# Preparation, slots and a rolled loop: an attention and ternary FFN layer with its twenty steps written out

### What is the reference?

```python
def attention(h):
    c_q, c_kv = h @ W_DQ + b_DQ, h @ W_DKV + b_DKV            # 32 latent columns each
    q = concat([heads(c_q @ W_UQ + b_UQ), heads(c_q @ W_QR + b_QR)])
    k = concat([heads(c_kv @ W_UK + b_UK), h @ W_KR + b_KR])  # the 32 rotary columns are shared by the heads
    v = heads(c_kv @ W_UV + b_UV)
    attn = softmax(q @ k.T / sqrt(160))
    return (attn @ v) @ W_O + b_O
def quantize(W):
    return clip(round(W / (mean(abs(W)) + 1e-5)), -1, 1)
x = x + attention(layernorm(x))
h = layernorm(x)
x = x + relu(h @ quantize(W1).T + b1) @ quantize(W2).T + b2
```

### What was edited?

All 20 steps are written out, so that every wait has a constant. Most tasks move to other slots; LEAD is 6. The products are issued in pairs of two key tiles, two pairs a group of heads, the second right behind the row sums. Transposing, scaling and rounding W1 and W2 move from step -1 to step 0, their loading to step -1. The mask rows of KS are written by VectorE and ScalarE where eight transfers wrote them. Batch 1 is loaded and normalized in step -2. ScalarE issues half of the first key transfers and the loads of the K weights; TensorE starts with 12 small matmuls (WARM = 12). GpSimd does the small arithmetic of the normalization that VectorE did.

```diff
-TASKS_A = {1: "G1", 3: "V", 9: "X0", 11: "X1", 13: "K", 16: "G0", 18: "GB", 30: "R"}
-TASKS_F = {0: "H4", 2: "H5", 4: "H6", 6: "H7", 8: "O0", 10: "O1", 12: "Y0", 14: "Y1", 16: "Y2", 18: "Y3",
-           20: "T0", 22: "T1", 24: "H0", 26: "H1", 28: "H2", 30: "H3"}
-LEAD = 4
-V_AT = {"LT1": (1, 0), "rec1": (1, 1), "H4": (2, 0), "back1": (2, 0), "un1": (2, 1), "G1": (3, 0),
-        "ln stats a": (3, 1), "H5": (4, 0), "ln stats b": (4, 1), "H6": (6, 0), "ln nmr": (7, 0), "H7": (8, 0),
-        "O0": (9, 0), "O1": (11, 0), "ln2 stats": (12, 1), "Y0": (13, 1), "K": (14, 0), "Y1": (15, 0),
-        "ln2 nmr": (15, 1), "LT0": (17, 0), "G0": (17, 0), "rec0": (17, 1), "Y2": (17, 1), "back0": (18, 0),
-        "un0": (18, 1), "GB": (19, 0), "Y3": (19, 1), "T0": (21, 0), "T1": (23, 0), "H0": (26, 0), "H1": (28, 0),
-        "H2": (30, 0), "H3": (31, 1)}
-S_AT = {"ln a": 7, "ln b": 8, "ln2 a": 17, "ln2 b": 18}
-G_AT = {"pow": 6, "pow2": 14, "b2": 19, "battn": 29, "H4": 3, "H5": 5, "H6": 7, "H7": 9, "H0": 27, "H1": 29, "H2": 31,
+TASKS_A = {0: "G1", 5: "V", 9: "X0", 11: "X1", 13: "K", 15: "GB", 18: "G0", 29: "R"}
+TASKS_F = {2: "H4", 4: "H5", 5: "H6", 6: "H7", 10: "O0", 12: "O1", 14: "Y0", 17: "Y1", 18: "Y2", 20: "Y3", 21: "T0",
+           23: "T1", 24: "H0", 25: "H1", 27: "H2", 31: "H3"}
+PAIR_AT, SUMS_AT = 8, 16
+S_LATE = {"O0": 1, "O1": 1, "Y3": 1, "V": 1, "H7": 1, "R": 1}
+LEAD = 6
+V_AT = {"G1": (0, 0), "LT1": (0, 0), "rec1": (1, 0), "back1": (1, 0), "un1": (3, 0), "H4": (3, 1),
+        "ln stats a": (3, 1), "ln stats b": (3, 1), "H5": (4, 0), "H6": (6, 0), "O0": (11, 0), "H7": (11, 1),
+        "O1": (12, 1), "K": (14, 1), "ln2 stats": (15, 0), "Y0": (16, 0), "LT0": (16, 1), "GB": (16, 1),
+        "rec0": (17, 0), "back0": (17, 0), "Y1": (18, 0), "Y2": (18, 1), "G0": (19, 0), "Y3": (20, 1), "un0": (21, 0),
+        "T0": (21, 1), "T1": (23, 1), "H0": (23, 1), "H1": (25, 1), "H2": (31, 0), "H3": (31, 1)}
+S_AT = {"ln a": 6, "ln b": 7, "ln2 a": 16, "ln2 b": 19}
+G_AT = {"battn": 0, "H4": 0, "pow": 3, "H5": 4, "H6": 7, "H7": 9, "pow2": 18, "b2": 20, "H0": 28, "H1": 28, "H2": 29,
         "H3": 31}
...
         def steps(eng, body):
-            for s in (-2, -1, 0, 1):
-                body(Step(s, NB))
-            with eng.Fori(1, NB // 2 - 1) as pair:
-                body(Step(pair * 2, NB, 0))
-                body(Step(pair * 2 + 1, NB, 1))
-            for s in range(NB - 2, NB + 2):
+            for s in range(-2, NB + 2):
                 body(Step(s, NB))
...
-            at = loads(w_k)
-            for j, (w, b) in enumerate(((W_DQ, b_DQ), (W_DQ, b_DQ), (W_DKV, b_DKV), (W_KR, b_KR))):
-                at(wk[:, :, j * DC:(j + 1) * DC], w.rearrange("(k p) c -> p k c", p=P))
-                at(bkc[j * DC:(j + 1) * DC, :], b.rearrange("(c a) -> c a", a=1))
-            at = loads(w_f1)
-            at(w1n, W1.rearrange("(n p) d -> p n d", p=P))
-            sp.wait_ge(mask_made, 1)
-            for i in range(2):
-                for t in range(NT):
-                    sp.dma_start(KS[i][KM:KS_ROWS, :, t * P:(t + 1) * P].bitcast(F32), onehot).then_inc(mask_in, 16)
-            at = loads(w_f2)
-            at(w2n, W2.rearrange("(n p) f -> p n f", p=P))
...
+                if not st.full and s == -2:
+                    sp.wait_ge(ga_full, a_index(st, "X1") + 1)
+                    sp.dma_start(xln[:, :, :], x[1].rearrange("(t p) d -> p t d", p=P)).then_inc(x_in, 16)
+                elif st.a and not (not st.full and s == -1):
                     sp.wait_ge(ga_full, a_index(before(st), "X1") + 1)
                     sp.dma_start(xln[:, :, :],
                                  x[bass.ds(s + 2, 1)].rearrange("a (t p) d -> p (a t) d", p=P)).then_inc(x_in, 16)
                     p = 1 - st.par
                     sp.wait_ge(ga_free, a_index(st, "G1") + 1)
+                    key_rows(p, 1)
+                    keys(p, 1, st.full or s > -1)
                     sp.dma_start(CQS[p][0:3 * DC, :].bitcast(F32), CQX[p][0:3 * DC, :].bitcast(F32)).then_inc(cqs_in, 16)
-                    sp.wait_ge(g_sent, (s + 2) * 16)
-                    key_rows(p, 1)
-                    keys(p, 1)
-                if st.ffn:
-                    send(st, 0)
-                    send(st, 1)
-                if st.a:
-                    sp.wait_ge(ga_free, a_index(st, "G0") + 1)
-                    keys(st.par, 0)
-                if st.ffn:
-                    send(st, 2)
+                if not st.full and s == -1:
+                    at = loads(w_f)
+                    at(w1n.rearrange("p (n d) -> p n d", n=NF), W1.rearrange("(n p) d -> p n d", p=P))
+                    for i in range(KD):
+                        at(w2n[i], W2[i * P:(i + 1) * P, :])
                 if st.a:
                     made, read = a_index(st, "GB") + 1, (s + 1) * N_KS * 16
                     sp.wait_ge(ga_free, made)
                     wait(sp, ks_in[1], read)
                     sp.dma_start(gscr[st.par].rearrange("a h s -> h a s"), grow[:, :, :].bitcast(F32)).then_inc(g_sent, 16)
                 if st.ffn:
-                    send(st, 3)
+                    send(st, 0)
+                if st.a:
+                    sp.wait_ge(ga_free, a_index(st, "G0") + 1)
+                    keys(st.par, 0, st.full or s > -1)
+                    sp.wait_ge(g_sent, (s + 3) * 16)
+                    if not st.full and s < 0:
+                        sp.wait_ge(mask_done[st.par], 1)
+                    key_rows(st.par, 0)
+                if st.ffn:
+                    for t in range(1, NT):
...
+            def norm(which, b):
+                pool.wait_ge(mv_done[which], b + 1)
+                g.tensor_tensor(vareps[:, which, :], mv[:, which, :, 1], epsc[:, :], ALU.add).then_inc(ve_done[which], 1)
+                g.tensor_tensor(negmean[:, which, :], mv[:, which, :, 0], negone[:, :], ALU.mult)
+                pool.wait_ge(ve_done[which], b + 1)
+                g.tensor_tensor(rstd[:, which, :], vareps[:, which, :], neghalf[:, :], ALU.pow).then_inc(rs_done[which], 1)
+                pool.wait_ge(rs_done[which], b + 1)
+                g.tensor_tensor(nmr[:, which, :], negmean[:, which, :], rstd[:, which, :],
+                                ALU.mult).then_inc(nm_done[which], 1)
...
+            def inner_weights(n):
                 if n == 0:
...
+                    act.wait_ge(w_f, 16 * N_F)
+                    a.activation(hh[:, 0:4, :].rearrange("p f s -> p (f s)"), w1n, ACT.Abs,
+                                 accum_out=gsum[:, 0:1]).then_inc(abs_done, 1)
...
+                i = n // 2 - 7
+                if n % 2 == 1 and 0 <= i < 8:
+                    act.wait_ge(turn_full, i + 1)
...
+                    a.activation(dst, GF[:, :], ACT.Identity, bias=negmagic).then_inc(turn_done, 1)
...
+            def first_keys(st, task, p):
+                gr = int(task[1])
+                act.wait_ge(ga_free, a_index(st, task) + 1)
+                for j in range(2, G):
+                    for k in range(3):
+                        act.dma_start(KS[p][k * DC:(k + 1) * DC, gr * G + j, :].bitcast(F32),
+                                      gst[j * DC:(j + 1) * DC, k % 2, :].bitcast(F32)).then_inc(ks_in[gr], 16)
...
+                        if not st.full and s == -2 and task == "G0":
+                            output_weights(0)
+                            dve.wait_ge(x_in, 32)
+                            ln_stats(xln, 0, 1, range(NT), True)
...
+                for i in range(WARM):
+                    mm(GF[:, 0:P], ident[:, :], ident[:, :], start=True, stop=True)
...
-                    if n == 0 and st.out:
-                        sums(s - 1, 1)
-                    if n == 16 and st.sm:
-                        sums(s, 0)
-                    if n == 1 and st.out:
-                        product(s - 1, 1 - st.par, 1, NT - 1)
-                    if n >= 5 and n % 4 == 1 and st.sm:
-                        product(s, st.par, (n - 5) // 16, (n - 5) // 4 % NT)
-                    if not st.full and s == -1:
-                        other_weights(n)
+                    for gr in range(NG):
+                        at = 16 * gr + SUMS_AT
+                        if n == at % SLOTS and (st.sm if at < SLOTS else st.out):
+                            b, p = (s, st.par) if at < SLOTS else (s - 1, 1 - st.par)
+                            sums(b, gr)
+                            product(b, p, gr, 2)
+                            product(b, p, gr, 3)
+                        if n == 16 * gr + PAIR_AT and st.sm:
+                            product(s, st.par, gr, 0)
+                            product(s, st.par, gr, 1)
+                    if not st.full and s == -1 and n in (12, 31):
+                        output_weights(2 if n == 12 else 3)
+                    if not st.full and s == 0:
+                        inner_weights(n)
```

(239 more changed lines are left out.)

165 lines of the change are left out of this document (46 added, 119 removed).

### What did one profiled run look like?

How to read it: one execution, slowest core, us unless ns; L and a number is a source line. 1 busy time by engine, 2 the same in 40 slices (tenths; PEclk the granted TensorE clock), 3 DMA queues, 4 the chain that set the end, 5 groups by cost and what they waited for, 6 DMA issues and landing times.

```text
span 1062.1 us, 17255 instructions
## 1 busy us (share of the span) xinstructions
PE 943.7 (89%) x5034; PEld 566.4 (53%) x5034; DVE 714.9 (67%) x1361; ACT 545.7 (51%) x966; POOL 587.2 (55%) x450
## 2 busy tenths in 40 slices
PE   4487899899999989899998989999998989999897
PEld 2154344565656555465555555565655646564566
DVE  2366658767677676867677676767777676764364
ACT  2234446555555555646465555555465555646432
POOL 1003535737486674737576573747576473759550
PEclk9988989999999999999999999999999999999998
DMA  7212212112021213112131312202121311110100
GB/s 180 74 43 63 72 38 72 39 44 77 25 78 48 81 38 86 44 34 76 28 82 43 86 38 66 64 25 77 37 82 38 91 38 46 56 47 2 40 14 27
DMA packets 51927, 59.39 MB, mean 56 GB/s; under 512 B 9920, under 2 KB 37376, under 8 KB 51808
## 3 DMA queue, kind: packets, MB, share of 16 engines
q1 hardware_dynamic: 51872, 58.80, 20.4%
HBM read 21.28 MB, written 8.91 MB: 28 GB/s over the span
## 4 chain that ended last, share of the span: by engine, by line
PE 66%; DVE 16%; issue 6%; ACT 5%; SPq 2%; DMA 2%; POOL 1%; DVEq 0%; ACTq 0%; POOLq 0%
PE bMX L910 9%; PE bST L898 9%; PE bU L883 9%; PE bGF L989 5%; PE bGF L990 5%; PE bGF L980 4%; DVE shift L694 4%; PE bGF L981 3%; PE bL L872 3%; PE bGA L939 3%; PE bL L874 3%; PE bGF L968 3%; DVE hh L781 2%; SPq L371 2%; ACT xln L547 2%
## 5 line engine op out<-in xcount | busy, mean ns | idle before, releaser
L694 DVE TENSOR_REDUCE shift<-bMX 128x1 fp32r<-128x512 f32 x512 | 346.9, 687 | 179.1 <-PE bMX L910 176.0
L542 ACT ACTIVATE E<-bST 128x512 f32<-128x512 f32 x512 | 295.5, 595 | 282.5 <-PE bST L898 271.2
L910 PE MATMUL bMX<-KS,CQX 98*128 98x512 f32 x512 | 232.0, 457 | 35.9 <-DVE shift L694 21.2
L469 POOL TENSOR_TENSOR esum<-E 128x512 f32<-128x512 f32 x128 | 162.9, 1285 | 129.3 <-ACT E L542 127.6
L898 PE MATMUL bST<-CQS,KS 106*128 106x512 f32 x512 | 229.3, 450 | 0.0
L898 PEld LDWEIGHTS bST<-CQS,KS 106*128 106x128 f32 x512 | 97.5, 191 | 147.8 <-issue 70.5
L469 POOL TENSOR_TENSOR esum<-esum,E 128x512 f32<-128x512 f32 x128 | 163.5, 1289 | 22.5 <-ACT E L542 22.5
L449 POOL TENSOR_TENSOR hl<-hid,hh 128x512 fp32r<-128x512 f32 x116 | 152.9, 1328 | 22.3 <-DVE hh L781 22.3
L910 PEld LDWEIGHTS bMX<-KS,CQX 98*128 98x128 f32 x512 | 100.1, 197 | 85.8 <-DVE shift L694 50.6
L472 POOL TENSOR_TENSOR x<-x,b2row 128x1024 f32<-128x1024 f32 x16 | 38.3, 2395 | 191.4 <-ACT yln L555 191.4
L883 PE MATMUL bU<-E,V 128*32 128x512 f32 x1024 | 139.8, 618 | 0.0
(11 more groups left out here) (157 smaller groups left out, 1076.3 us busy)
## 6 DMA issues: line engine op xcount, KB each, us to landing
KS<-gst SPq DMA_DIRECT2D x384, 64.0 KB
xln<-in_L_attn_h_t SPq DMA_DIRECT2D x16, 512.0 KB, 4.2
x<-in_L_attn_h_t SPq DMA_DIRECT2D x16, 512.0 KB, 3.7
out<-ob SPq DMA_DIRECT2D x64, 128.0 KB, 1.7
CQS<-CQX SPq DMA_DIRECT2D x16, 192.0 KB, 2.5
E<-in_L_ffn_W SPq DMA_DIRECT2D x2, 1024.0 KB, 6.0
E<-in_L_attn_W_O SPq DMA_DIRECT2D x1, 1024.0 KB
gscr<-grow SPq DMA_DIRECT2D x16, 32.0 KB
```

The lines of the kernel that those rows point to most:

```text
L469: g.tensor_tensor(esum[:, j, :], first, E[:, kt, j, :], ALU.add).then_inc(es_done, 1)
L542: a.activation(E[:, kt, j, :], ST[n % 2][:, :], ACT.Exp, scale=SCALE).then_inc(e_done, 1)
L694: v.reduce_max(shift[p][:, t, KM + head:KM + head + 1], MX[m % 2][:, :], AX.X).then_inc(mx_done, 1)
L910: mm(MX[m % 2][:, :], CQX[p][:, t * P:(t + 1) * P], KS[p][0:KM, head, :], start=True, stop=True).then_inc(mx_full, 1)
```

### What were the times without the change?

| what | value |
|---|---|
| median of three runs | 1062.72 us (1060.54 to 1066.49) |
| profiled execution, own time | 1064.33 us |
| its span | 1062.1 us |
| TensorE (PE) busy | 943.7 us, 89% of the span |
| VectorE (DVE) busy | 714.9 us, 67% |
| GpSimd (POOL) busy | 587.2 us, 55% |
| ScalarE (ACT) busy | 545.7 us, 51% |
| mean granted TensorE clock | 0.979 of full speed |

### Faster or slower?

New time over old: 0.9334, so faster.

The changed kernel takes 992.57 us (median of four runs, 989.83 to 995.82) against 1063.59 us; the ratio is 0.9334, with a 95% interval of 0.9288 to 0.9379. The profiled execution took 994.99 us, its span is 993.2 us.

What follows compares the result with a forecast made beforehand. The prediction took TensorE to set the pace in steady steps, with the front only partly busy. It summed 1062.7 - 18 (steady steps) - 8 (before first MX) - 24 (to first product) + 5 (step 0) = 1018 us, range 985 to 1048.

Steps and rivals of the forecast that it cites:

- Constants in place of register waits: Steady steps: constants replace register waits to fill TensorE's idle gaps; one of three parts of 1.3 us a step.
- The scores for the maxima (MX) six slots ahead: Steady steps: MX issued six slots ahead to fill TensorE's gaps; one of three parts of 1.3 us a step.
- Products in pairs: Steady steps: paired products make TensorE switch tasks less often; one of three parts of 1.3 us a step.
- 4.3 us of TensorE's idle time: Steady steps: about 7% of a 60.3 us step is TensorE idle; the change can only fill those gaps.
- The front: Work before the steady steps: 8 us less before the first MX, 24 us less after it, 5 us given back.
- The first MX: Start of the kernel: split key-transfer queue, no mask transfers and later feed-forward loads bring it 8 us earlier.
- step 0 with the ternary weights: Step 0 gets the ternary weights' 32 transposes, expected to cost 5 us.
- the 24 us between the first MX and the first product: Batch 1 normalized earlier and ternary weights moved to step 0 cut this 63 us stretch by about 24 us.
- The way to the other side: G0 eight slots before MX, twelve key transfers: 5 us wait in 14 steps, about 1088 us; slower: 0.07.
- the steady term: Steady steps: filling TensorE's gaps gains 1.3 us a step, 18 us over 14 full steps; the less certain term.

### Why was the prediction right in direction and range, and wrong in its terms?

The main cause of the 71 us is the steady steps: 60.3 us became 55.0, and eleven of them carry 57.7 of the 68.9 us between the two spans. Of the 5.3 us, 2.0 are the paired products: with them taken apart again the changed kernel took 1020.27 us for 992.57, and a step 57.1 us. The other 3.3 us came with the new slots, the normalization on GpSimd and three matmuls that now take 128 rows, and they come without the pairs as well. The pairs pay in the new slots and not in the old: put alone into the kernel before, they made it 1135.25 us for 1064.64.

- **Constants in place of register waits** were one of three things to which the forecast gave 1.3 us a step together. They gave next to nothing. The kernel before with all steps written out took 1064.59 us, ratio 0.9989 [0.9969, 1.0009]; the changed one with its loop put back took 998.56 us, and its steps were 0.3 us longer where the granted clock held.
- **The scores for the maxima (MX) six slots ahead** of the score tiles were the second. They gave nothing: with a lead of four the changed kernel took 991.52 us.
- **Products in pairs** were the third, rightly, and far too small. The pairs alone are worth 2.0 us a step in the new slots. The forecast sought its gain in 4.3 us of TensorE's idle time, which it took as all there was to win, but most of what the pairs save was not idle: with the products one by one TensorE was busy 54.77 us in a step, with pairs 53.12, for the same matmuls. This is the step that failed: a busy TensorE was read as a TensorE at work.
- **The other slots had no price in the forecast.** TensorE's idle time fell from 4.3 to 1.8 us a step. TensorE no longer waits for the maxima, for the normalized rows of the next batch, and for gst and ob, which VectorE makes for the keys and the output: 33.4 / 9 = 3.7 us a step. It waits 0.9 us a step more for yl, an input of the feed-forward tasks, and 0.3 for CQX, the query rows. With the lead, the pairs or the normalization taken back one at a time, about 0.5 us a step of idle time came back at most, so the greater part of this is left to the slots, by exclusion. One place in the order can cost much: with the feed-forward task Y1 one slot earlier, ahead of the row sums, the changed kernel took 1025.4 us, 33 us more, where the forecast gave 18 us to all the steady steps. What TensorE waited for there was a bank that VectorE had not yet emptied (1.5 us a step). That VectorE no longer stands idle at the transpose of the row sums (3.11 us before) is not shown to be what TensorE gained from: with Y1 earlier VectorE stood there 3.54 us again, and TensorE did not wait for it.
- **The normalization on GpSimd is a smaller part.** With it back on VectorE the changed kernel took 1005.3 us, 13 us more, of which the clock's falls are about half.
- **The front was forecast to get 8 + 24 - 5 = 27 us shorter and got 6.9 us shorter by batch 3.** The first MX came 6.3 us earlier (8 forecast), and step 0 with the ternary weights got 4.2 us longer (5 forecast). The term that failed is the 24 us between the first MX and the first product, which was worked out from no row: it measured 8.6 us (62.92 us became 54.35). The first product now stands three slots later in its step, so that these two points say somewhat too little; the time from the projection K of batch 1 to that of batch 2 does not hang on it, and did not change (45.47 and 45.40 us). Up to K of batch 1, which is normalized earlier now, 4.7 us were won: it comes 17.4 us behind the first MX, where it came 22.1 us behind. From there the path over the projections and the key transfers to the first MX of batch 1, from 50.75 to 69.58 us, takes 18.8 us, as long as the same path takes for batch 0 (17.9 us). On the chain in it, and behind it, stands work that the change moved there: ScalarE writes mask rows for 3.61 us from 50.05 us on, and takes up the result of K about 1 us late; and from 76.73 us on it sums the magnitudes of W1 and W2, 4.0 us of the chain ahead of the first product. So part of the ternary work that was to leave this stretch still lies in it. The granted clock was lower here too, 0.55 for 0.74 between 60 and 80 us. No run tested any of these alone.
- **The way to the other side, transfers of the keys too slow for eight slots, did not come.** No wait for a key transfer is among TensorE's in nine steady steps.

The errors ran against each other: the steady term was 18 us forecast over 14 steps and 57.7 measured over eleven, the front 27 forecast and 6.9 measured. That 1018 us had the time in its range is therefore in part luck. What stays open is how the 5.3 us a step divide: the single parts taken back one by one (pairs 2.0, normalization 1.2, loop 0.6 us a step, the clock's falls among them) leave about 1.5. Of these some 0.7 us lie in the matmuls on 128 rows, by their starts (2.24 us a step became 1.52); no run took them back, nor the four ob buffers where there were two. The rest is left to the order of the slots. But the parts are not independent, as the 70 us of the pairs in the old slots show, and the old slots as a whole were not run in the changed kernel.

### What carries over to other kernels?

A long block on one engine (here sums and a pair of products, some 3.6 us) can save time in one order of the tasks and cost it in another: the same pairs won 28 us in the new slots and cost 70 in the old. Move the block and the work of the other engines together, and judge neither alone. Read a busy TensorE against the spacing of its matmuls, and not against its idle time only: counted from start to start, the products alone held it 7.97 us a step one by one and 7.37 in pairs. Writing out a loop can win what engines wait for registers; that was nothing in the kernel before and at most 6 us in the changed one.

### What did the runs show of the hardware that was not expected?

The same pause can cost the clock or not. With the normalization back on VectorE, two neighbouring steps have the same matmuls and the same pause of 1.04 us ahead of the first H task; then the pair of products takes 1.92 us in one and 2.94 us in the other:

```profile
453.81 0.47 PE L1087 MATMUL bGF<-yh,w1T 128*128 128x512 f32 x1 [1.04 <-DVE yl L861]
...
454.90 1.92 PE L979 MATMUL bU<-E,V 128*32 128x512 f32 x16
...
509.34 0.47 PE L1087 MATMUL bGF<-yh,w1T 128*128 128x512 f32 x1 [1.04 <-DVE yl L861]
...
511.01 2.94 PE L979 MATMUL bU<-E,V 128*32 128x512 f32 x16
```

By window, TensorE was busy 2.58 of 4 us before the fall, and 0.61 of the clock was granted in the next 4 us; in the step without a fall it was busy 2.58 us at the same place too (450.46 to 454.46 us):

```profile
506.00:510.00 4.00, 2.58 (x12) 1.57 (x11) 2.83 (x5) 2.46 (x5) 4.00 (x3) 0.96 0.48 110
510.00:514.00 4.00, 4.00 (x20) 1.05 (x19) 1.79 (x2) 0.69 (x1) 2.75 (x3) 0.61 0.51 150
```

Such a step is 1.6 us longer (57.14 for 55.54). The changed kernel has one of them among its eleven (56.53 us), and this run has five. So a pause of 1 us can be followed by a loss greater than itself; that this pause sets off the fall is not shown. The Trainium skill, TensorE: Matmul & The Clock Gate, A second HAM failure mode: psum-queue depth-cycling, tells of a kernel whose short idle times between groups of matmuls made the clock go back and forth between its two levels; this trace agrees in that the clock goes back and forth, with 1.6 us a time.
